# TensorE takes the side products of a group before the distances of the next group, in both layers of a two-layer graph network

### Which function is being tuned?

```python
# layer 0
a = einsum('ehd,ehd->eh', q[src], k[dst]) / sqrt(D)
sa = segment_softmax(a, dst)
agg = segment_sum(v[src] * sa[:, :, None], dst)
# layer 1
e  = leaky_relu(e_src[src] + e_dst[dst]);   a  = segment_softmax(e, dst)
h_neigh = segment_sum(a[:, :, None] * h_src[src], dst)
h_edge  = (X_edge @ W_edge.T);  e_edge = einsum('ehd,hd->eh', h_edge, attn_edge)
a2 = segment_softmax(leaky_relu(e_edge + e_dst[dst]), dst)
h_edge_agg = segment_sum(a2[:, :, None] * h_edge, dst)
x = x + h_dst + h_neigh + h_edge_agg
```

### Which lines change?

In `step_pe` the call of `side(i, k - 1)` is moved ahead of `distances_T(i, k)`. Nothing else differs; `side` and `distances_T` keep their own waits.

```diff
                         for k in range(RING):
+                            if valid(k - 1):
+                                side(i, k - 1)
                             if valid(k):
                                 distances_T(i, k)
-                            if valid(k - 1):
-                                side(i, k - 1)
                             if k % BLK == 1 and valid(k - BLK - 1):
                                 rows(i, k // BLK - 1, valid(k))
```

### What does the profiler show before the change?

One profiled execution on the slowest core, in us unless ns is written; L12 is line 12 of the kernel. 1 busy time (PEld: TensorE's weight loads), 2 busy tenths in 40 slices (PEclk: granted clock), 3 DMA queues, 4 the chain that ended last, 5 costly groups with the idle time before them and its releaser, 6 DMA issues. The chain is left out here.

```text
span 5206.7 us, 102323 instructions
## 1 busy us (share of the span) xinstructions
PE 3488.7 (67%) x23782; PEld 3054.9 (59%) x23783; DVE 3325.3 (64%) x9454; ACT 1962.4 (38%) x4313; POOL 3291.1 (63%) x3357
## 2 busy tenths in 40 slices
PE   0856666666666666667203478888888888888886
PEld 0345555555555555556102267777777777777775
DVE  5555555656565555656695267777777777777776
ACT  0523333333333333333233244444444444444443
POOL 0077777777777777772350277777777777777771
PEclk9967788888788888877557688998989898898897
DMA  5665555555555555552301655554545455454544
GB/s 127 212 170 164 161 161 161 163 166 165 158 165 160 165 158 166 165 158 64 103 0 56 94 120 116 116 119 113 117 112 120 114 116 116 115 115 114 120 114 115
DMA packets 898714, 681.19 MB, mean 131 GB/s; under 512 B 440125, under 2 KB 742322, under 8 KB 898355
## 3 DMA queue, kind: packets, MB, share of 16 engines
q1 hardware_dynamic: 765547, 349.89, 26.8%
q0 software_dynamic: 133120, 330.78, 24.4%
HBM read 628.32 MB, written 51.80 MB: 131 GB/s over the span
## 5 line engine op out<-in xcount | busy, mean ns | idle before, releaser
L584 POOL DMA_INDIRECT ARENA<-qv_table,ARENA x1664 | 1575.2, 947 | 816.0 <-issue 481.1
L584 POOL DMA_INDIRECT ARENA<-hs_table,ARENA x1664 | 1585.9, 953 | 755.6 <-issue 487.0
L667 PE MATMUL banks<-ARENA 128*128 128x128 f32 x9984 | 1549.8, 314 | 121.2 <-issue 119.7
L667 PEld LDWEIGHTS banks<-ARENA 128*128 128x128 f32 x9984 | 1425.6, 225 | 162.2 <-issue 161.5
L698 ACT ACTIVATE ARENA<-banks 128x512 f32<-128x512 f32 (+1 forms) x832 | 497.1, 598 | 946.8 <-PE banks L604 836.5
L604 PE MATMUL banks<-ARENA,NODE 128*128 128x512 bf16 x832 | 358.1, 430 | 709.8 <-ACT ARENA L715 692.0
L818 DVE TENSOR_TENSOR ARENA<-ARENA,banks 128x512 f32<-128x512 f32 (+1 forms) x832 | 785.6, 944 | 0.1
L787 DVE TENSOR_TENSOR ARENA<-ARENA,banks 128x512 f32<-128x512 f32 x416 | 286.2, 688 | 770.7 <-PE banks L613 616.0
L620 PE MATMUL banks<-ARENA 128*128 128x132 f32 x3328 | 673.7, 337 | 0.0
L725 ACT COPY SUM<-banks 128x512 f32 x416 | 244.1, 587 | 1111.3 <-DVE ARENA L831 1103.8
L613 PE MATMUL banks<-ARENA 128*128 128x128 f32 x3328 | 600.3, 340 | 20.5 <-DVE ARENA L787 18.1
(11 more groups left out here) (169 smaller groups left out, 3550.3 us busy)
## 6 DMA issues: line engine op xcount, KB each, us to landing
ARENA<-ks_table SPq DMA_DIRECT2D x1664, 64.0 KB
ARENA<-in_xe_T SPq DMA_DIRECT2D x416, 256.0 KB
ARENA<-qv_table,ARENA POOLq DMA_INDIRECT x1664
ARENA<-flag_table SPq DMA_DIRECT2D x416, 64.0 KB
ARENA<-ed_table SPq DMA_DIRECT2D x1664, 3.0 KB
ARENA<-hs_table,ARENA POOLq DMA_INDIRECT x1664
qv_table<-ARENA SPq DMA_DIRECT2D x100, 128.0 KB
ks_table<-ARENA SPq DMA_DIRECT2D x100, 128.0 KB
```

The lines of the kernel that those rows point to most:

```text
L584: pool.indirect_dma_start(out=ring[k][:, j * width:j * width + row], out_offset=None, in_=table, in_offset=bass.IndirectOffsetOnAxis(ap=in ...
L667: last = nc.tensor.matmul(at, tile(msg[r % 2], j * S + s), tile(onehot[r % 2], j), start=j == 0, stop=j == GT - 1, skip_group_check=True)
```

### How fast was the old version?

| | value |
|---|---|
| median of 3 runs | 5208.14 us |
| profiled execution, own time | 5208.52 us |
| its span | 5206.7 us |
| mean granted TensorE clock | 0.826 of full speed |
| TensorE matmuls busy | 3488.7 us, 67% |
| VectorE busy | 3325.3 us, 64% |
| GpSimd busy | 3291.1 us, 63% |
| ScalarE busy | 1962.4 us, 38% |
| GpSimd gathers, layer 0 | 1664 of 947 ns, and 481.1 us idle put down to issue |
| GpSimd gathers, layer 1 | 1664 of 953 ns, and 487.0 us idle put down to issue |
| TensorE idle ahead of the weights' transposes (L642) | 182.1 us, after VectorE's L931 |

### What was predicted before the run?

Layer 0 was taken as bound by a loop through all engines, then GpSimd's gathers; layer 1 in many steps by TensorE alone. 5208 - 60 + 135 = 5283 us, predicted as 5280 us, range 5190 to 5350 us.

### Did it help?

| | before | after |
|---|---|---|
| median of 4 runs | 5209.99 us (5199.74 to 5215.35) | 5460.32 us (5459.12 to 5473.39) |
| profiled execution's span | 5206.7 us | 5458.7 us |
| granted TensorE clock, mean | 0.826 | 0.822 |

What follows compares the result with a forecast made beforehand.

Steps and rivals of the forecast that it cites:

- Layer 0 gains some 60 us: Layer 0: side products and logits leave the all-engine loop, GpSimd's gathers set the floor; at most 90 us, 60 us taken.
- a step that TensorE alone binds: Layer 1: with side products moved ahead, TensorE waits for ScalarE's one-hot; a step grows from 3.62 to 4.52 us.
- TensorE's spare time in VectorE's softmax: Layer 1: spare time takes up about half of a block's eight steps; three to four pay, 135 us in all.
- The way to the other side: Layer 1: TensorE's 7.3 us idle per block takes up nearly all of 7.2 us added; 5148 us; chance of faster 0.15.

### Why was the prediction wrong: layer 1 had far less spare time than it was given?

The forecast was 5280 us, slower by 72 us; the kernel takes 5460 us, slower by 250 us.

*Layer 0 gains some 60 us, because the side products and logits leave a loop through all engines and GpSimd's gathers become the limit.* Right: its gathers ran for 2146 us before and 2084 us after, one in 1.252 us, which is their own pace. With the new order in layer 0 alone the whole kernel took 5138 us, 1.1% less than before.

*In layer 1 a step that TensorE alone binds grows from 3.62 to 4.52 us, since the side products no longer cover ScalarE's one-hot.* Right in mechanism and size: such a step took 4.49 us, 0.69 us of it idle behind the one-hot. With the sums put between the two distances, and the side products still first, the step was 3.59 us and the kernel 5203 us.

*TensorE's spare time in VectorE's softmax takes up about half of the eight steps of a block, and three to four of eight pay, 135 us in all.* This is the step that failed: layer 1 lost 316 us. The wait for the one-hot was paid 302 times in 416 steps. These are six steps of every eight: all but the two in which TensorE transposes logits or weights between its two distances and waits for VectorE there. At 0.87 us a step (4.49 less 3.62) that is some 263 us, about twice the forecast. The idle time that was to swallow the delay hardly gave way: all of TensorE's other waits in layer 1 shrank by 38 us. The likely reason, argued from the program and the waits and not tested, is that they stand in a chain that runs through TensorE's own sums: VectorE's softmax is cut into parts that stand between joins, each join waits for TensorE's sums of the step before, and so the softmax comes later when TensorE does. VectorE's joins waited 316 us for TensorE's sums in layer 1, and 295 us before. An idle stretch whose end moves with the delay is no spare time.

*A rival* is that ScalarE's later evacuation of the sums held VectorE up ahead of the softmax. With VectorE's additions moved behind the softmax the kernel became 63 us slower than the changed one instead of faster, but TensorE then waited for the additions. With TensorE's sums put between the two distances, VectorE still waited 219 us for the evacuation (228 us in the changed kernel), and yet 254 of the 316 us were back. So the evacuation can be no more than a part of the 62 us left there.

*A term was missing.* The forecast put nothing for a read of registers. Behind the wait for the one-hot, TensorE's sequencer reads sixteen offsets, 1.1 us twice a block, and it begins only when the wait is over. The side products used to run on meanwhile; now they don't, and the idle time ahead of the sums grew from 44 to 115 us in layer 1. With the read moved ahead of the wait the kernel took 5285 us instead of 5460 us. That is 175 us less for some 115 us of idle time, part of it through fewer groups at the slow clock. The mean over layer 1 doesn't show the clock's part (0.89 granted before and after): the time at the slow level fell more often on the sums (118 of 416 groups instead of 84).

*The way to the other side, all of the delay swallowed by idle time for 5148 us,* did not happen, as the idle time did not swallow it.

The main cause of the measured outcome is thus that in layer 1 the side products were, in six steps of eight, the only work between TensorE's handing of the distances to ScalarE and its need of ScalarE's answer. Taken away, they make each of these steps 0.87 us longer. Over the layer, from TensorE's first distances to its last sums, its work took 2525 us instead of 2200 us. The start and end times in the traces divide the 324 us so:

| | us |
|---|---|
| waits for the one-hot | +208 |
| distances that no longer overlap the next product | +57 |
| idle time ahead of the sums, the register reads | +70 |
| slower sums (mean 2.43 instead of 2.30 us a group) | +55 |
| faster side products | -25 |
| all other waits | -38 |
| other matmuls | -3 |

(By the gathers, which begin and end earlier, the layer lost 316 us.) With half of the side products behind the distances again and the read ahead of the wait, layer 1 took 2160 us against 2138 us before, and the kernel 5159 us. How much of that the early read would have won in the old order was not measured.

### What carries over to other kernels?

Before moving work ahead of a hand-over to another engine, look at what is left to run between the hand-over and the answer, in each stage by itself: the same order won 62 us where a loop through four engines set the pace, and lost 316 us where TensorE was dense. Count idle time as able to swallow a delay only if what ends it does not itself run behind the engine that is delayed. Count the steps in which nothing else stands in the gap: here they were six of eight, and all six paid. Place register reads ahead of a wait, not behind it, where they stand bare (173 us here with the side products whole, 119 us with them halved), and keep enough work on both sides of a hand-over; half of the side products, 0.68 us, was enough to cover a 0.69 us wait.

### What did the runs show of the hardware?

- TensorE's sequencer stood still with the wait in front of a matmul: a read of sixteen registers, 1.10 us, and the register work ahead of it began 0.06 us behind the end of the awaited one-hot. It was so in all 125 reads of layer 1 that have such work ahead of them, before and after the change. Where the read was put ahead of the wait, the 1.00 us gap was gone.
- A read of sixteen registers took 1.10 us on TensorE's sequencer. VectorE reads two sets of sixteen once in sixteen groups in layer 1, and sat idle 7.3 us ahead of its next join there.
- TensorE's matmuls show two levels of the clock, 1.2 and 2.4 GHz: sixteen sum matmuls took 2.00 us with a granted clock of 1.00 (from 4012.88 us on), and 3.63 us with one of 0.51 (from 4001.07 us on), behind 2.29 us idle for the softmax's weights. The Trainium skill, "TensorE: Matmul & The Clock Gate", section "Part 1: The HAM clock gate (the "warmup" mystery)", says that a gate passes half of the 2.4 GHz pulses to an array that has been idle and all of them to a busy one; the two durations, 1.8 to one, agree with that.
